# A decoder layer on one core: the engine loops of all three stages written out

## The diff under test

Loops become Python loops.

The loops of every engine in the three stages are written out when the program is built. Each count that a wait compares with, each row of a DMA and each column of a tile is then a constant of its instruction. `snap` of an integer and `bass.ds` with an integer give constants too, and `wait_apart` adds its own increment only where the count is not an integer. The order of the instructions of each engine, their tiles and their waits are the same.

```diff
@@ -101,12 +102,7 @@
 
 def schedule(eng, body):
 
-    for n in (0, 1, 2, 3):
-        body(*batches(n))
-    with eng.Fori(1, 6) as i:
-        body(Batch(i + 1, 1), Batch(i + 1, 0), Batch(i, 1), Batch(i, 0))
-        body(Batch(i + 2, 0), Batch(i + 1, 1), Batch(i + 1, 0), Batch(i, 1))
-    for n in (14, 15, 16, 17):
+    for n in range(B + 2):
         body(*batches(n))
 
 
@@ -730,12 +726,7 @@
 def conv_schedule(body):
 
     def run(eng):
-        for n in range(-3, 4):
-            body(Step(n // 2, n % 2))
-        with eng.Fori(2, 14) as i:
-            body(Step(i, 0))
-            body(Step(i, 1))
-        for n in range(28, 35):
+        for n in range(-3, CH + 3):
             body(Step(n // 2, n % 2))
     return run
 
@@ -1196,12 +1187,9 @@
 
         def rounds(eng, body):
 
-            for parity in range(2):
-                body(0, 0, parity)
-            for first, last, e in ((1, 4, 0), (4, 8, 1)):
-                with eng.Fori(first, last) as k:
-                    for parity in range(2):
-                        body(e, k, parity)
+            for e, b in itertools.product(range(2), range(BLOCKS // 2)):
+                for parity in range(2):
+                    body(e, e * BLOCKS // 2 + b, parity)
 
         @block.sync
         def _(sp):
@@ -1269,10 +1257,10 @@
                     load(0, 0, 0, z=False)
             load(0, 0, 1)
             store(0, 0, 0)
-            with sp.Fori(1, 4) as k:
+            for k in range(1, 4):
                 pair(0, k, 0)
             pair(1, 4, 0)
-            with sp.Fori(5, 8) as k:
+            for k in range(5, 8):
                 pair(1, k, 1)
             store(1, 2 * BLOCKS - 1, 1)
             for parity in range(2):
@@ -1439,9 +1427,9 @@
             pe.wait_ge(b1_out, 1)
             pe.wait_ge(routed, 2)
 
-            with pe.Fori(0, 2) as e, pe.Fori(0, 4) as b:
+            for e, b in itertools.product(range(2), range(BLOCKS // 2)):
                 for parity in range(2):
-                    it = pe.snap(e * 8 + b * 2 + parity)
+                    it = e * BLOCKS + b * 2 + parity
 
                     def hidden(j):
                         if parity == 0:
```

More of the change, by code:

```diff
@@ L14 @@
+import itertools
 from contextlib import ExitStack
```

## What the kernel has to compute

```python
x = x + attn(layernorm(x), Wqkv, bqkv, Wo, bo)     # 16 batches, 256 rows, 512 columns; 16 heads, rotary, causal
x = x + xattn(ctx, ctx, layernorm(x), taps, D)     # products of pairs of ctx channels, convolved along 512, times q
...
def ffn(hidden, gate_w, w1, b1, w2, b2):           # on layernorm(x), 4096 rows
    router_logits = x @ gate_w.T
    _, sel = jax.lax.top_k(router_logits.sum(axis=0), 2)
    rw = softmax(router_logits[:, sel], axis=1)
    h = gelu(einsum('nd,kdf->knf', x, w1[sel]) + b1[sel][:, None, :])   # F = 2048
    y = einsum('knf,kfd->knd', h, w2[sel]) + b2[sel][:, None, :]
    return einsum('nk,knd->nd', rw, y)
x = x + ffn(layernorm(x), ...)
```

## Baseline

| | before |
|---|---|
| median of 3 runs | 2866.52 us |
| profiled execution, own time | 2859.64 us |
| its span | 2857.9 us |
| mean granted TensorE clock | 0.968 |
| TensorE matmuls busy | 2650.8 us (93%) |
| VectorE busy | 1437.0 us (50%) |
| ScalarE busy | 1153.2 us (40%) |
| GpSimd busy | 835.2 us (29%) |
| VectorE busy in 1100 to 1240 us (convolution) | 139.38 us of 140.00 |
| one step of the convolution on VectorE, loop | 15.58 us |
| the same, first two steps written out behind the loop | 15.58 and 15.61 us |
| instructions with busy time | 44532 |
| instruction queues, fetched | 1.65 MB and 0.32 MB |

### Profiler output for the unedited kernel

One profiled execution on the slowest core, in us unless ns is written; L12 is line 12 of the kernel. 1 busy time (PEld: TensorE's weight loads), 2 busy tenths in 40 slices (PEclk: granted clock), 3 DMA queues, 4 the chain that ended last, 5 costly groups with the idle time before them and its releaser, 6 DMA issues.

```text
span 2857.9 us, 44532 instructions
## 1 busy us (share of the span) xinstructions
PE 2650.8 (93%) x14984; PEld 2305.6 (81%) x14984; DVE 1437.0 (50%) x2819; ACT 1153.2 (40%) x2829; POOL 835.2 (29%) x770
## 2 busy tenths in 40 slices
PE   6999999999996888888699999999999999999998
PEld 5888888888885777777588787887878878788787
DVE  5777877778765999999632121121221221112111
ACT  4666666666654555555342222222222222222222
POOL 2433333233316999999200000000280000000000
PEclk8999999999987999999799999999999999999999
DMA  6464655646443454444441111011230111001100
GB/s 136 76 103 87 98 96 88 106 79 98 86 68 93 120 146 128 138 136 126 156 143 59 60 59 54 7 59 60 80 121 22 60 60 59 30 31 59 60 15 15
DMA packets 129964, 234.02 MB, mean 82 GB/s; under 512 B 12312, under 2 KB 20792, under 8 KB 129824
## 3 DMA queue, kind: packets, MB, share of 16 engines
q1 hardware_dynamic: 125104, 223.12, 32.5%
q0 software_dynamic: 2560, 8.39, 0.9%
q10 hardware_dynamic: 2160, 0.53, 0.1%
HBM read 131.18 MB, written 50.50 MB: 64 GB/s over the span
## 4 chain that ended last, share of the span: by engine, by line
PE 49%; issue 1%; DMA 0%; DVE 0%; ACT 0%; SPq 0%; DVEq 0%; ACTq 0%
PE moe_bank L746 16%; PE moe_bank L745 16%; PE moe_bank L747 16%; DMA w_stage<-in_w 0%; DVE w_lo L1391 0%; SPq L1258 0%; SPq L1262 0%; DVE x_rows L1422 0%; ACT w_hi L1321 0%; DVE h_lo L1405 0%; SPq L1250 0%; ACT hid L1335 0%; ACT h_hi L1339 0%; DVE tile_sum L1354 0%; ACT w_hi L1322 0%
## 5 line engine op out<-in xcount | busy, mean ns | idle before, releaser
L1405 DVE TENSOR_TENSOR h_lo<-hid,h_hi 128x512 fp32r<-128x512 f32 x256 | 183.3, 716 | 1112.4 <-ACT h_hi L1339 1112.4
L1335 ACT ACTIVATE hid<-moe_bank,b_cols 128x512 f32<-128x512 f32 x256 | 176.7, 690 | 1058.2 <-PE moe_bank L747 1058.2
L746 PE MATMUL moe_bank<-z_lo,w_hi 128*128 128x512 f32 x1024 | 405.2, 396 | 14.7 <-issue 14.7
L745 PE MATMUL moe_bank<-z_hi,w_hi 128*128 128x512 f32 x1024 | 404.2, 395 | 9.0 <-issue 6.3
L747 PE MATMUL moe_bank<-z_hi,w_lo 128*128 128x512 f32 x1024 | 403.5, 394 | 0.0
L745 PE MATMUL moe_bank<-w_hi,h_hi 128*128 128x512 f32 x1024 | 398.5, 389 | 0.6 <-DVE h_lo L1405 0.6
L746 PE MATMUL moe_bank<-w_lo,h_hi 128*128 128x512 f32 x1024 | 398.3, 389 | 0.0
L747 PE MATMUL moe_bank<-w_hi,h_lo 128*128 128x512 f32 x1024 | 398.3, 389 | 0.0
L745 PE MATMUL conv_bank<-kv_hi,taps_hi 128*128 128x320 f32 (+1 forms) x640 | 202.9, 317 | 45.1 <-DVE terms L1015 21.8
L746 PEld LDWEIGHTS moe_bank<-z_lo,w_hi 128*128 128x128 f32 x1024 | 195.6, 191 | 57.8 <-issue 16.9
L745 PEld LDWEIGHTS moe_bank<-z_hi,w_hi 128*128 128x128 f32 x1024 | 195.4, 191 | 52.8 <-issue 12.1
(11 more groups left out here) (188 smaller groups left out, 5716.3 us busy)
## 6 DMA issues: line engine op xcount, KB each, us to landing
q_stack<-r_hi SPq DMA_DIRECT2D x64, 256.0 KB, 5.6
k_stack<-r_hi SPq DMA_DIRECT2D x64, 256.0 KB, 5.9
z_hi<-zT_d SPq DMA_DIRECT2D x16, 1024.0 KB, 7.6
z_lo<-zT_d SPq DMA_DIRECT2D x16, 1024.0 KB, 9.4
x_rows<-x_d SPq DMA_DIRECT2D x16, 1024.0 KB, 8.4
x_in<-in_x SPq DMA_DIRECT2D x16, 512.0 KB, 4.5
q_stack<-r_lo SPq DMA_DIRECT2D x32, 256.0 KB, 7.0
k_stack<-r_lo SPq DMA_DIRECT2D x32, 256.0 KB, 7.2
```

Of the source, the lines that this page charges most:

```text
L745: pe.matmul(out, lhs[0], rhs[0], start=first, stop=False)
L746: pe.matmul(out, lhs[0], rhs[1], start=False, stop=False)
L1335: act.activation(hid[:, j % 2, :], h_bank[j % 4][:], ACT.Gelu_apprx_tanh, bias=b1_cols[:, e, j:j + 1]).then_inc(h_bank_free, 1)
L1405: dve.tensor_tensor(h_lo[:, j % 2, :], hid[:, j % 2, :], h_hi[:, j % 2, :].bitcast(F32), ALU.subtract).then_inc(h_low, 1)
```

## Forecast, written ahead of the run

The prediction took different engines to bound the kernel in turn: TensorE in the experts, a ring of TensorE, ScalarE and VectorE in attention, VectorE in the convolution. 37 + 9 = 46 us off 2866.5 gave 2820 us, between 2802 and 2846.

## Timing with the edit

The edit saved 1.4% of the run time.

The kernel with all loops written out takes 2827.89 us (median of 4 runs, 2825.73 to 2831.57), the kernel before 2868.07 us (median of 4 runs): 40.2 us less, ratio 0.9862 with a 95% interval of 0.9841 to 0.9884. The change made it faster by 1.2 to 1.6%, and the time lies inside the forecast range.

The account below looks back on a forecast made before the run.

Parts of the forecast that it names:

- 37 us from the experts: Expert stage, TensorE: each of 7 returns of its loop costs 5.3 us, all saved when written out, 37 us.
- Attention, 9 us: Attention, ring of TensorE, ScalarE and VectorE: ten batches each 1.0 us shorter than 50.6 us, of which 9 us counted.
- Convolution, 0 us: Convolution: VectorE is busy without a gap, a step takes about 15.58 us with or without loop, so 0 us gained.
- Several times more code to fetch: All engines: written-out code means several times more straight-line fetching, expected to keep up; no cost counted.
- The slower case: Five engines' longer code comes late, 1.5 us per batch, step and round: 96 us lost against 46 won, 2916 us; slower 0.04.

Follow-up runs that it names:

- the loop of 2 turns: The kernel before, with TensorE's expert loop as 2 turns of 8 rounds in place of 8 turns of 2 rounds: 2827.53 us, ratio 0.9866.

## Looking back

### Why the prediction was near in its sum and wrong in one term

The forecast was 2820 us from two terms, 37 us from the experts and 9 us from attention; measured were 2827.9 us, 40.2 us less than before (ratio 0.9862, interval 0.9841 to 0.9884, or 33 to 46 us). The 37 us of the experts alone lie well inside this interval; the sum of 46 us lies at its end.

- **Main cause: TensorE's expert loop was fetched anew at each of its 7 returns.** The prediction read gaps of "issue" between pairs of rounds, 179.5 us apart where 768 matmuls need 174.2 us, and made 7 x 5.3 = 37 us of them. Of the 5.3 us, 3.0 are standing still (21.0 us of "issue" over 7 returns) and 2.3 are lost behind the stands, where the matmuls run slower for a while, as the prediction read it. The expert stage went from 1425.3 to 1388.3 us, 37.0 us. With this loop alone written out the kernel took 2822.1 us (ratio 0.9852) and the stage 1388.4 us, so nothing else of the change was needed.
- **The prediction charged the cost to each return of the loop; it is the place of the loop's head in the code.** With all loops kept and 8 idle instructions put ahead of this one, the kernel took 2825.0 us, ratio 0.985, and its expert stage 1388.4 us. The loop's body has 1613 instructions. Code comes in blocks of 256; the head stood 5 instructions ahead of the end of a block, so the body touched 8 blocks, and TensorE's instruction queue carried 101 packets where the code is 38 long. With the head 3 instructions behind the line the body touches 7 blocks, and the queue carried 38. With 195 idle instructions instead of 8 the body touches 8 blocks again, the queue carried 102 packets, and the kernel took 2853.95 us: it is not the delay or a shift as such. The loops of the other four engines were never fetched anew: their queue carried 0.32 MB where their code is 0.321 MB. After a lost head the first block comes 0.7 us late or more (0.7 to 1.6 in the kernel before), the next 3.1 us or more after the first stand began; in the kernel before only one matmul lay between, so TensorE stood twice, 0.7 and 1.9 us at the return that was looked at closely, and behind the longer stand the granted clock fell to its lower level, 1.2 GHz, for a while (0.91 from 1770 to 1790 us; matmuls of 0.63 us instead of 0.39). With 20 instructions left in the first block (every loop but this one written out) a return cost 1.9 us, and with 66 left (195 idle instructions ahead of the loop) 1.4 us; behind such returns the granted clock was 1.00 (1770 to 1790 us and 1788 to 1808 us). In these runs the engine had more matmuls to do before the next block was due, and the slow stretch went with the long stand.

  The Trainium skill, page "Runtime: NRT & Kernel Launch", section "Instruction fetch mechanics", states blocks of 16 KB, a buffer of 128 KB for TensorE, and that a taken branch whose target lies outside the current window of two pages forces a fetch. The runs agree on the block (1.65 MB in 101 packets), and 7 blocks kept and 8 lost with one more fetched ahead fit a buffer of 8. The same section also says that two 16 KB lines are all there is; the 38 packets with 7 blocks in the loop contradict that for TensorE, and the measurement decides.
- **Attention, 9 us: this step failed.** The prediction compared 50.6 us for a batch in the loop with one single interval of 49.6 us ahead of it and took the difference for the loop's cost. Written out, ten batches take 50.56 us each in the trace against 50.62 us before. Single intervals of the kernel after lie between 48.9 and 52.4 us from 172 to 727 us, and inside the loop of the kernel before one is 49.4 us (320.02 to 369.38), so one of them proves nothing. With attention's loops alone written out the kernel took 4.3 us less (0.3 to 8.3), and its expert stage, whose loop head moved by the way, is 3.2 us shorter in the trace (1425.3 to 1422.1), while its batches of attention take 50.57 us. TensorE stands in attention on ScalarE's exponentials, 26.6 us before and 25.8 us after over the same stretch; written-out code changes nothing there. TensorE's loop body in attention, 1523 instructions, lies in 6 blocks and was not fetched anew: the 101 packets before are explained without it.
- **Convolution, 0 us: held.** The step is 15.58 us before and 15.59 us after, and VectorE is busy 139.38 of the 140.00 us from 1100 to 1240 us in both.
- **Several times more code to fetch, in a straight line, with the fetch keeping up: the last held, the first did not.** TensorE's code grew from 38 to 120 blocks, but what it fetched only from 101 to 120 packets, as the loop was fetched again and again before. No gap of "issue" is left in the experts between rounds. In the convolution (900 to 1400 us) TensorE's gaps of "issue" grew from 11.4 to 31.3 us, but VectorE sets the pace there, and the step stayed at 15.6 us. The reason given, that "some thousands of instructions" run straight inside a pair of rounds, was read too high: TensorE's body for a pair is 1613 instructions.
- **The slower case, code coming late all over, did not come about**, with five engines running straight through.

Still open: the kernel with everything written out was about 6 us slower than the one with only TensorE's expert loop written out (2827.9 and 2822.1 us; the intervals of the ratios overlap). In its trace the experts begin 4.6 us later than before; in the kernel with all but that loop written out, which has the same code for attention, they begin at 1424.73 us, as before. From 60 to 175 us, where 3.5 of the 4.6 us are lost, the granted clock was 0.89 in the first and 0.93 in the second, and 0.93 in the kernel before. This points to scatter of the clock between executions and not to the code, but it was not tested. Open as well: the medians fell by 40.2 us where the two traces differ by 32.4 us. The 8 us between are the distance of the profiled execution of the kernel before from its median.

### What to carry to other kernels

Count TensorE's instruction packets on the page (queue q8 here): when they times 256 instructions come to more than the engine's code, a loop is being fetched anew, and the surplus divided by the returns says how many blocks (here 63 over 7 returns, so 9: the 8 of the body and one more). A long hot loop is then cured by writing it out (1.4 to 1.5% here), or, where its body fits 7 blocks, by moving its head just behind a block's line, which brought the same 1.5% with 8 idle instructions. A body short enough to fit wherever it lies should do as well, which was not tested. The place is fragile: with the other stages' loops written out, code that TensorE runs long before, the head moved by 15 instructions against the block's line and a return cost 1.9 instead of 5.3 us. A difference between a loop and the straight code beside it is only evidence if it is larger than the scatter of the single intervals.

### What the runs showed of the hardware that was not expected

- TensorE holds a loop whose body lies in 7 blocks of 256 instructions (38 packets, no stand) and loses one in 8 (101, 102, 124 and 141 packets, 63 more than the code is long).
- After a return to a lost head the second block arrives 3.1 to 4.5 us after the stand began: 3.1 to 4.1 us at the 7 returns of the kernel before, 3.2 to 4.5 us with all but this loop written out, 4.2 us at the one return of the loop of 2 turns. The longest, 4.1 and 4.5 us, stand where the second expert begins. Whether the other engines' loops are written out makes no clear difference.
- Instructions that do no more than wait for a count long reached are not free: with 195 of them TensorE stood 21.7 us ahead of the experts, where it had waited 2.8 us before, so about 0.1 us each. With 8, the first expert matmul started 0.6 us later than before (1418.29 against 1417.70).
- Register work and waits against registers inside TensorE's loop cost nothing that a trace shows while the engine is fed: 1388.4 us for the stage with them and without them.
